# Reordered root steps in the pair loop, and a 128-row spread with a PSUM product in the recurrence

## The edit

GpSimd's three root steps move from ahead of the join in the ticks 2, 3 and 4 to between the join and the low half of the ticks 1, 2 and 3. ScalarE's cast of the root's high half (`rstd[0:64]`) moves ahead of its cast of the second operand in the same tick. In pass 2 the spread's weights are 128 rows instead of 2, zero but for the first two, and the moving operand has 126 rows of zeros, copied by DMA from a zeroed tile once for each of the two buffers. The scaled block `xr` moves from SBUF to two PSUM banks, and the spread's result has one pair of banks instead of two, so that the spread of block n waits for the product of block n - 1.

```diff
-        xr = carve(CHAINS * BT * COLS).rearrange("p (h n) -> p h n", h=CHAINS)
...
-        ones2 = sb("ones2", [2, 128], F16)
+        ones2 = sb("ones2", [128, 128], F16)
+        blank = sb("blank", [128, TN], F16)
...
-        rcbank, pre = [banks[0:2], banks[2:4]], [banks[4:6], banks[6:8]]
+        rcbank, pre = banks[0:2], [banks[4:6], banks[6:8]]
+        xr = [banks[2 + h][:, 0:BT * COLS] for h in range(CHAINS)]
...
+            def pad_group_rstd(q):
+
+                sp.dma_start(rg[q][2:128].rearrange("p b s t -> p (b s t)").rearrange("p (n t) -> p n t", t=TN),
+                             blank[2:128, :].unsqueeze(1).broadcast_to([126, GROUP * TOK // TN, TN])).then_inc(s_pad, 16)
...
             load_group_rstd(0)
+            pad_group_rstd(0)
             sp.wait_ge(s_passa, 1)
             load_group_rstd(1)
+            pad_group_rstd(1)
             load_group_tokens(1)
...
             # GpSimd, tick(j)
-                if n is not None and at == 2:
-                    pool.wait_ge(s_norm, (n - 1) * NSTEPS + 1)
-                    pool.tensor_tensor(newton, newton, var[0:64, :], ALU.mult).then_inc(s_norm, 1)
-                if n is not None and at == 3:
-                    pool.wait_ge(s_norm, (n - 1) * NSTEPS + 3)
-                    pool.tensor_tensor(newton, newton, est, ALU.mult).then_inc(s_norm, 1)
-                if n is not None and at == 4:
-                    at_least(pool, s_ul, min(j - LAG_ULOW, STEPS))
-                    pool.wait_ge(s_fold, min(j, STEPS))
-                    pool.wait_ge(s_norm, (n - 1) * NSTEPS + 5)
-                    pool.tensor_tensor(rstd[n % 2][64:128, :], newton, rstd[n % 2][0:64, :], ALU.subtract).then_inc(s_norm, 1)
-                    pool.wait_ge(s_norm, n * NSTEPS)
                 t = Step(j, 0)
                 if t.live and t.n >= FILL:
                     ...
                     join_and_fold(pool, t)
+                if n is not None and at == 1:
+                    pool.wait_ge(s_norm, (n - 1) * NSTEPS + 1)
+                    pool.tensor_tensor(newton, newton, var[0:64, :], ALU.mult).then_inc(s_norm, 1)
+                if n is not None and at == 2:
+                    pool.wait_ge(s_norm, (n - 1) * NSTEPS + 3)
+                    pool.tensor_tensor(newton, newton, est, ALU.mult).then_inc(s_norm, 1)
+                if n is not None and at == 3:
+                    at_least(pool, s_ul, min(j - LAG_ULOW, STEPS))
+                    pool.wait_ge(s_fold, min(j + 1, STEPS))
+                    pool.wait_ge(s_norm, (n - 1) * NSTEPS + 5)
+                    pool.tensor_tensor(rstd[n % 2][64:128, :], newton, rstd[n % 2][0:64, :], ALU.subtract).then_inc(s_norm, 1)
+                    pool.wait_ge(s_norm, n * NSTEPS)
                 t = Step(j, LAG_ULOW)
...
             # ScalarE, tick(j): from the tick's end to ahead of the second operand's cast
+                if n is not None and at == 3:
+                    act.wait_ge(s_norm, (n - 1) * NSTEPS + 4)
+                    if n >= 5:
+                        act.wait_ge(s_rst[n % 2], 32 * min((n - 3) // 2, OWN_PAIRS // 2))
+                    act.copy(rstd[n % 2][0:64, :], newton).then_inc(s_norm, 1)
                 t = Step(j, LAG_U)
...
             # VectorE
-            dve.memset(ones2[:, :], -1.0 / RSCALE).then_inc(s_fixed, 1)
+            dve.memset(ones2[:, :], 0.0).then_inc(s_fixed, 1)
+            dve.memset(blank[:, :], 0.0).then_inc(s_fixed, 1)
...
+            dve.memset(ones2[0:2, :], -1.0 / RSCALE).then_inc(s_fixed, 1)
...
-                    dve.tensor_tensor(xr[:, h].rearrange("p (t c) -> p c t", t=BT),
+                    dve.tensor_tensor(xr[h].rearrange("p (t c) -> p c t", t=BT),
                                       chunk[q % 2][...],
-                                      rcbank[n % 2][h][:, 0:BT * COLS].rearrange("p (c t) -> p c t", t=BT),
+                                      rcbank[h][:, 0:BT * COLS].rearrange("p (c t) -> p c t", t=BT),
                                       ALU.mult).then_inc(s_xr, 1)
...
-                    dve.tensor_copy(xr_h[:, n % 2, h], xr[:, h]).then_inc(s_xrh, 1)
+                    dve.tensor_copy(xr_h[:, n % 2, h], xr[h]).then_inc(s_xrh, 1)
...
-                    dve.tensor_tensor(xr_l[:, n % 2, h], xr[:, h], xr_h[:, n % 2, h], ALU.subtract).then_inc(s_xrl, 1)
+                    dve.tensor_tensor(xr_l[:, n % 2, h], xr[h], xr_h[:, n % 2, h], ALU.subtract).then_inc(s_xrl, 1)
...
             # TensorE, spread_block(n, h)
                 if (n % BPG, h) == (0, 0):
                     pe.wait_ge(s_rg[q % 2], 16 * (q // 2 + 1))
-                at_least(pe, s_xr, CHAINS * (n - 2) + h + 1)
-                pe.matmul(rcbank[n % 2][h][:, 0:BT * COLS], ones2[:, :],
-                          rg[q % 2][0:2, IPC * h:IPC * (h + 1), :, t0:t0 + BT].rearrange("p b s t -> p (b s) t"),
+                    pe.wait_ge(s_pad, 16 * min(q + 1, 2))
+                at_least(pe, s_xr, CHAINS * (n - 1) + h + 1)
+                pe.matmul(rcbank[h][:, 0:BT * COLS], ones2[:, :],
+                          rg[q % 2][:, IPC * h:IPC * (h + 1), :, t0:t0 + BT].rearrange("p b s t -> p (b s) t"),
                           start=True, stop=True).then_inc(s_rc, 1)
```

More of the change, by code:

```diff
@@ L144, in sem @@
             return ctx.enter_context(nc.semaphore(name))
-        ARENA = 47060
+        ARENA = 46576
         arena = sb("arena", [128, ARENA])
@@ L302, in metaformer_layer @@
         s_rg = [sem(f"group_rstd_loaded{i}") for i in range(2)]
+        s_pad = sem("rstd_rows_padded")
         s_rc = sem("rstd_block_spread")
@@ L625, in tick @@
                     act.activation(newton, newton, ACT.Identity, bias=less[:, 0:1]).then_inc(s_norm, 1)
[L626 to L631, removed]
             act.preload_act_table_set("natural_log_exp_and_others")
@@ L681, in _ @@
             dve.memset(less[:, :], -1.5).then_inc(s_fixed, 1)
-            dve.wait_ge(s_fixed, 10)
+            dve.wait_ge(s_fixed, 11)
+            dve.memset(ones2[0:2, :], -1.0 / RSCALE).then_inc(s_fixed, 1)
             dve.memset(sel_one[:, 31:32], 1.0 / C).then_inc(s_fixed, 1)
@@ L1024, in spread_block @@
                     pe.wait_ge(s_rg[q % 2], 16 * (q // 2 + 1))
-                at_least(pe, s_xr, CHAINS * (n - 2) + h + 1)
-                pe.matmul(rcbank[n % 2][h][:, 0:BT * COLS], ones2[:, :],
-                          rg[q % 2][0:2, IPC * h:IPC * (h + 1), :, t0:t0 + BT].rearrange("p b s t -> p (b s) t"),
+                    pe.wait_ge(s_pad, 16 * min(q + 1, 2))
+                at_least(pe, s_xr, CHAINS * (n - 1) + h + 1)
+                pe.matmul(rcbank[h][:, 0:BT * COLS], ones2[:, :],
+                          rg[q % 2][:, IPC * h:IPC * (h + 1), :, t0:t0 + BT].rearrange("p b s t -> p (b s) t"),
                           start=True, stop=True).then_inc(s_rc, 1)
-            pe.wait_ge(s_fixed, 13)
+            pe.wait_ge(s_fixed, 15)
             for j in range(TICKS):
@@ L1099, in _ @@
                     at_least(pe, s_one_xr, n)
-                    pe.matmul(banks[1][:, 0:OWN * FB], ones2[:, :], one_rg[0:2, :, t0:t0 + FB],
+                    pe.matmul(banks[1][:, 0:OWN * FB], ones2[0:2, :], one_rg[0:2, :, t0:t0 + FB],
                               start=True, stop=True).then_inc(s_one_rc, 1)
```

## The program it belongs to

```python
# x: (128, 128, 56, 56), 3x3-like shifted conv from W, then a recurrence over 3136 tokens
x = x + conv(_ln_c(x), W)                     # layer norm over channels
t = _to_tokens(x)                             # (B, T, C)
...
Wx = einsum('bti,hi->bth', _ln_t(t), W)       # layer norm over channels again
mean, var = Wx.reshape(B * T, H).mean(0), Wx.reshape(B * T, H).var(0)
Wx = (Wx - mean) * rsqrt(var + 1e-5) * gamma + beta
yt = sigmoid(Wx[:, t] + yt @ V.T)             # scan over t, from zero
...
x = _from_tokens(t + ys, x)
```

## The kernel as it stood

| | |
|---|---|
| time before, median of 3 | 2708.49 us (2707.37 to 2709.03) |
| profiled execution, its time / span of its slowest core | 2693.6 us / 2691.7 us |
| spans of the eight cores | 2686.6 to 2691.7 us |
| granted TensorE clock of the cores, mean | 0.986 to 0.989 |
| busy: TensorE matmul | 2501.1 us (93%) |
| busy: VectorE | 2357.8 us (88%) |
| busy: GpSimd | 2131.3 us (79%) |
| busy: ScalarE | 1929.1 us (72%) |

### One profiled run, no edit

How to read it: one execution, slowest core, us unless ns; L and a number is a source line. 1 busy time by engine, 2 the same in 40 slices (tenths; PEclk the granted TensorE clock), 3 DMA queues, 4 the chain that set the end, 5 groups by cost and what they waited for, 6 DMA issues and landing times.

```text
span 2691.7 us, 50602 instructions; the slowest of 8 cores (2686.6 to 2691.7 us)
## 1 busy us (share of the span) xinstructions
PE 2501.1 (93%) x18284; PEld 1059.3 (39%) x18284; DVE 2357.8 (88%) x3484; ACT 1929.1 (72%) x3408; POOL 2131.3 (79%) x1217
## 2 busy tenths in 40 slices
PE   5999999999999999999999999999999999799996
PEld 1333333333333333333333333333333333366664
DVE  4577789999999999999999999999999999888885
ACT  3666667777777777777777777777777776466664
POOL 5677779999999999999999999999999994354444
PEclk7999999999999999999999999999999999899998
DMA  8978787777777777777777777777777753304522
GB/s 203 277 205 252 213 249 198 191 189 187 189 187 187 191 189 190 189 191 189 190 190 190 188 188 192 188 190 188 191 189 187 188 162 114 133 13 181 193 96 97
DMA packets 75009, 492.29 MB, mean 183 GB/s; under 512 B 9820, under 2 KB 11008, under 8 KB 60672
## 3 DMA queue, kind: packets, MB, share of 16 engines
q1 hardware_dynamic: 74760, 488.99, 69.0%
HBM read 437.27 MB, written 51.69 MB: 182 GB/s over the span
## 4 chain that ended last, share of the span: by engine, by line
POOL 55%; PE 25%; issue 15%; DVE 2%; DMA 1%; SPq 1%; ACT 0%; POOLq 0%; DVEq 0%; ACTq 0%
POOL arena L352 29%; POOL arena L527 21%; PE banks L1071 7%; PE banks L935 4%; PE banks L1055 3%; PE banks L981 3%; POOL arena L509 2%; POOL rstd L515 2%; PE banks L950 2%; PE banks L967 2%; PE banks L1026 2%; PE banks L922 1%; DMA band_dram<-arena 1%; DMA arena<-x 1%; POOL arena L505 0%
## 5 line engine op out<-in xcount | busy, mean ns | idle before, releaser
L352 POOL TENSOR_TENSOR arena<-arena 128x896 f32<-128x896 f32 x440 | 920.1, 2091 | 293.2 <-ACT arena L600 288.9
L527 POOL TENSOR_TENSOR arena<-arena 128x896 f16<-128x896 f32 x448 | 856.3, 1911 | 38.8 <-ACT arena L612 36.4
L935 PE MATMUL banks<-arena,cw_all 64*128 64x448 f16 x7056 | 744.5, 353 | 38.1 <-DVE arena L754 32.6
L577 ACT ACTIVATE arena<-arena 128x896 f32<-128x896 f32 x448 | 426.4, 952 | 321.0 <-DVE arena L754 317.5
L771 DVE BATCH_NORM_STATS2 arena<-banks 128x6 f32<-128x448 f32 x896 | 516.2, 618 | 1.7 <-PE banks L950 1.6
L754 DVE TENSOR_TENSOR arena<-arena,banks 128x896 f32<-128x896 f32 x448 | 480.0, 1071 | 17.4 <-DMA arena<-x 1.8
L935 PEld LDWEIGHTS banks<-arena,cw_all 64*128 64x128 f16 x7056 | 320.3, 94 | 442.8 <-issue 119.7
L950 PE MATMUL banks<-arena,wc_h 128*128 128x448 f16 x1792 | 486.2, 353 | 4.8 <-POOL arena L527 3.8
L762 DVE TENSOR_TENSOR arena<-arena,banks 128x896 f32<-128x896 f32 x448 | 483.6, 1079 | 5.5 <-PE banks L922 3.6
L967 PE MATMUL banks<-arena,sel_pair 128*32 128x448 f32 x896 | 429.0, 562 | 34.8 <-DVE arena L352 17.7
L600 ACT ACTIVATE arena<-arena 128x896 f32<-128x896 f32 x448 | 426.3, 952 | 28.3 <-DMA arena<-x 20.3
(11 more groups left out here) (125 smaller groups left out, 2830.9 us busy)
## 6 DMA issues: line engine op xcount, KB each, us to landing
arena<-x SPq DMA_DIRECT2D x64, 1792.0 KB, 11.0
arena<-x SPq DMA_DIRECT2D x124, 784.0 KB, 19.0
arena<-x SPq DMA_DIRECT2D x64, 1344.0 KB, 15.2
arena<-x SPq DMA_DIRECT2D x132, 448.0 KB, 12.6
arena<-x SPq DMA_DIRECT2D x124, 336.0 KB, 15.4
x_dram<-arena SPq DMA_DIRECT2D x8, 3136.0 KB, 19.7
arena<-x_dram SPq DMA_DIRECT2D x4, 6272.0 KB, 21.8
out_x<-arena SPq DMA_DIRECT2D x4, 6272.0 KB, 19.5
```

Of the source, the lines that this page charges most:

```text
L352: eng.tensor_tensor(low, low, two_steps(k + TN, up_at(t)), ALU.add).then_inc(s_fold, 1)
L527: pool.tensor_tensor(ul[:, t.n % 3], xs[:, t.pair % XSLOTS, :, TN * t.g:TN * (t.g + 1)], uh[:, t.n % 3], ALU.subtract).then_inc(s_ul, 1)
L577: act.activation(x1sq[:, t.n % 2], xs[:, t.pair % XSLOTS, :, TN * t.g:TN * (t.g + 1)], ACT.Square).then_inc(s_sq1, 1)
L935: return pe.matmul(dst, w[half, tap, :], xhl[half, t.n % XHSLOTS, a, :, tap:tap + width], start=first, stop=last)
```

## Expected

In the pair loop TensorE, VectorE and GpSimd were almost equally full, with TensorE waiting for the root; 68 us there plus 34 us in pass 2 minus 2 us gave 100 us, so 2609 us, range 2570 to 2662.

## Timing with the edit

Run time went down by 2.5%.

| | before | after |
|---|---|---|
| time, first comparison | 2708.76 us | 2640.6 us; ratio 0.9748 (0.9724 to 0.9771) |
| time, both again side by side on one chip | 2694.84 us | 2639.27 us; ratio 0.9798 (0.9777 to 0.9819) |
| span of the slowest core in the profile | 2691.7 us | 2638.1 us |

The change makes the kernel faster. Of the four executions of the kernel after in the first comparison two ran at a lower granted clock (2781 and 2874 us), and 2640.6 us is the median of the other two; the other times are medians over all executions, which leaving out such slow ones moves by less than 1 us. The kernel after takes the same time on both occasions; the kernel before does not (2708.8 and 2694.8 us), and its profiled execution (2693.6 us) belongs with the second.

What follows compares the result with a forecast made beforehand.

Steps and rivals of the forecast that it cites:

- a term for the pair loop: Pair loop: the earlier root step ends TensorE's 1.21 us wait, taken as 1.1 us by some 62 pairs: 68 us.
- Pass 2, forecast 34 us: Recurrence: 128-row spread avoids the late weight load after the 2-row spread; 0.43 us per block by 80 blocks, 34 us.
- VectorE, which the forecast feared might bind pass 2: Recurrence: VectorE has 0.63 us idle per block, so PSUM reads that cost it more may bind.
- One pair of spread banks and the padding (2 us in the sum): Pass 2: single spread buffer free in time; one-time padding perhaps a few us exposed, 2 us subtracted in the sum.
- The root step ahead of the low half arrives early enough: Pair loop, GpSimd: rstd should come almost 1.9 us earlier, which covers the 1.21 us that TensorE's spread waits.
- The forecast's strongest case for a slower kernel (2800 us): Pair loop: three low halves delayed about 1.1 us each, projection waits, 1.5 us per pair lost, pass 2 gains nothing; slower 0.04.
- ScalarE's earlier cast only feeds the chain: Pair loop, ScalarE: the earlier cast of the root only feeds the root chain; no gain of its own was given.

## Afterwards

### Why the prediction was right in direction and range, with a term for the pair loop three times too large

The forecast was 2609 us, 100 us faster than the 2708.5 us it started from; the kernel takes 2639 to 2641 us. Side by side on one chip the gain is about 55 us. The main cause of the measured gain is the spread on 128 rows: with the spread alone put back on 2 rows the kernel took 2672.0 us against 2639.3 us, 33 us, and the recurrence 335.2 us against 302.6 us. The reordering in the pair loop gives the other 21 us (2673.5 us alone, against 2694.2 us).

- **Pass 2, forecast 34 us: right in size, and in cause but for one detail.** The forecast was that weight loads start late around a spread on 2 rows. The pass 2 part alone gave 32.7 us, and the trace 34.7 us. The sign had been that the time step with the two spreads took 1.42 us where the others took 0.92 us, with weight loads that waited for "issue". With 128 rows it takes 0.98 us. The 2-row weights were loaded 0.41 us after the recurrent weights, the 128-row weights 0.21 us after them. The detail: the forecast named only the load behind the 2-row product, but that one came 0.10 us late (0.30 us against 0.20 us), and the 2-row weights' own load 0.20 us. The Trainium skill, page "TensorEngine Tiling (Array Packing)", section "Key Properties", says that changing the tiling mode, not just the tile, drains TensorE; a load that can't start beside the running product when the row count changes, and can when it doesn't, agrees with that. Whether a 2-row product among 128-row ones is such a change of mode, no run here shows.
- **VectorE, which the forecast feared might bind pass 2, does not: right.** Its cast from PSUM grew from 451 to 614 ns, but the product shrank from 930 to 625 ns. It still waits 27 us in all for the spread. But it owes some of that room to the shorter product: its 280 us of work with the product in SBUF would fill 92% of the 302.6 us that the recurrence now takes, and that combination was not run.
- **One pair of spread banks and the padding (2 us in the sum) cost little: right.** The change of passes takes 30.9 us against 30.7 us before. TensorE's spread products wait 2.4 us in all for the product that frees its bank.
- **The root step ahead of the low half arrives early enough, and TensorE's 1.21 us wait goes: right.** In the stretch from 1000 to 2100 us TensorE's products waited 38.7 us for the root, and then not at all.
- **That this is worth 1.1 us per pair, 68 us: wrong.** This is the step that failed. The pair period fell from 34.07 to 33.67 us, 0.40 us, which came to 20.3 us over the pair loop. The forecast priced the pair by the wait that ends (1.21 us, taken as 1.1) and held against it only TensorE's busy time (room for about 2 us). Right behind the root wait stood GpSimd's unchanged work: from the join of tick 1 to the low half of tick 6 it is busy without a gap for 26.9 us, before the change and after. The profile page of the kernel before had 55% of the chain that ended last on GpSimd. The low halves that moved behind the root steps are what TensorE's projection then waits for: 0.5 us per pair on its products and up to 0.9 us on its weight loads. VectorE's 0.8 us wait per pair did not go; it moved from the spread's result to the convolution's. Leaving out half of the low half (2.6 us per pair) in the three ticks of the root steps removed both waits, took the period to 32.78 us and the kernel to 2589.7 us, with VectorE's and TensorE's work as it was. So GpSimd's work set the pair, and the other engines had room for a period 1.29 us shorter than before. That the same work in a better order could reach the forecast 1.1 us is not shown.
- **The forecast's strongest case for a slower kernel (2800 us) named the right mechanism with the wrong size.** It said that the delayed low halves would make the projection wait. They do, for 0.5 us per pair on its products, but the pair still gains 0.40 us where that rival had it lose 1.5 us.
- **ScalarE's earlier cast only feeds the chain: right, and it is worth nothing.** With the cast back in its old place the kernel took 2638.97 us against 2639.27 us. In the trace the cast ends at 1512.57 us and GpSimd takes its result at 1516.01 us, after its join.
- **The starting point.** The forecast's base of 2708.5 us was 14 us above what the same kernel took beside every later run (2694.2 and 2694.8 us). That takes the first ratio to 0.9748, and no trace shows where those 14 us lie. They also bring the forecast nearer than its working was: of the 100 us in the sum the traces find 54, and 54 us off 2708.5 us would have been 2655 us, still in the range of 2570 to 2662 us. The range held by its width.

### What to carry to other kernels

When a change moves work instead of removing it, do not price it by the wait that it ends, but by the next wait behind it: sum the work of the engine that is reordered between its own two idle times (here 26.9 us without a gap, before and after) and ask who consumes its outputs that now come later. A small product with few rows between products of 128 rows can cost time through the weight loads around it, though its own time is no longer (here 371 ns on 2 rows, 365 ns on 128, medians); padding it to 128 rows was worth 0.43 us per pair of such products. Look for it where a step with the small product is longer than its neighbours and its weight load waits for nothing but issue.

### What the runs showed of the hardware that I had not expected

VectorE's product with an output stride of 448 bytes took 930 ns when it wrote to SBUF and 625 ns when it wrote the same pattern to PSUM, with the same operands in. Its fp32 to fp16 cast of 448 elements took 451 ns from SBUF and 614 ns from PSUM. With the spread on 2 rows both forms gave nearly the same recurrence, 336.3 us (SBUF) and 335.2 us (PSUM), so there neither bound it.
